# Lengths ahead of the projection, weights ahead of the copies, in the messages stage of a graph network

### Which function is being tuned?

```python
x0, x1 = up0[snd], up1[snd]                       # projected rows of the senders
m0e = tpw[:, 0] * x0 * sh0[:, None] + tpw[:, 3] * jnp.einsum('ecx,ex->ec', x1, sh1) * inv3
m1e = tpw[:, 1][:, :, None] * x0[:, :, None] * sh1[:, None, :] + tpw[:, 2][:, :, None] * x1 * sh0[:, None, None]
msg0 = jax.ops.segment_sum(m0e, rcv, num_segments=n)
msg1 = jax.ops.segment_sum(m1e, rcv, num_segments=n)
A0 = msg0 @ W_lin0
A1 = jnp.einsum('ncx,cd->ndx', msg1, W_lin1)
vv = jnp.sum(A1 * A1, -1)                         # the lengths
B0 = Wc0[:, 0] * A0 + Wc0[:, 1] * A0 * A0 + Wc0[:, 2] * vv + Wc0[:, 3] * A0 ** 3 + Wc0[:, 4] * A0 * vv
B1 = (Wc1[:, 0] + Wc1[:, 1] * A0 + Wc1[:, 2] * A0 * A0 + Wc1[:, 3] * vv)[..., None] * A1
o0 = B0 @ WB0 + sc0
o1 = jnp.einsum('ncx,cd->ndx', B1, WB1) + sc1
```

### Which lines change?

PE now makes the lengths of group n - 1 right after the second radial part and ahead of the projection of group n + 1. ACT makes the weights of group n - 1 right after the squares, ahead of the copies of the projection and of the square root of group n + 3. No instruction is added or taken away, and DVE's and POOL's lists are the same.

```diff
 # ACT, step n
                     if 0 <= n - 1 <= EG:
                         squares(n - 1)
+                        weights(n - 1)
                     if 0 <= n + 1 < EG:
                         ups(n + 1)
                     if 0 <= n + 3 < EG:
                         act.wait_ge(stats_ready, n + 4)
                         act.activation(sd[:, (n + 3) % 4, :], mv[:, (n + 3) % 4, :, 1], ACT.Sqrt, bias=s.eps[:, 0:1]).then_inc(sd_ready, 1)
-                    if 0 <= n - 1 <= EG:
-                        weights(n - 1)
...
 # PE, step n
                         linear(n - 1)
                     if 0 <= n < EG:
                         radial(n, 1)
+                    if 0 <= n - 1 <= EG:
+                        lengths(n - 1)
                     if 0 <= n + 1 < EG:
                         pe.wait_ge(ring_empty, fills["turn", n + 1, 1] + 1)
                         mix(n + 1, "up", xt, w_up, GR)
-                    if 0 <= n - 1 <= EG:
-                        lengths(n - 1)
```

### What did one profiled run look like?

The page is one execution under the profiler, slowest core; times in us unless marked ns, Lnnn a source line. Parts: engine busy times, 40 slices in busy tenths (PEclk is TensorE's granted clock), DMA queues, the critical chain, the costliest instruction groups (busy, mean ns, idle before and its releaser), DMA issues. The chain is left out here.

```text
span 3159.0 us, 54629 instructions
## 1 busy us (share of the span) xinstructions
PE 2650.8 (84%) x18588; PEld 2378.4 (75%) x18588; DVE 2172.3 (69%) x6220; ACT 1837.8 (58%) x4038; POOL 1644.7 (52%) x1578
## 2 busy tenths in 40 slices
PE   6567499329999999999998688959989646999997
PEld 5456334129999999999998466737779635999997
DVE  5467578538777777777776577748967686566564
ACT  4446378416667666676665677739968501444443
POOL 7467637756777777777773455321111103456552
PEclk8779699659999999999999899979999868999999
DMA  8777689752132332332331333216757501111110
GB/s 260 235 227 209 198 242 240 220 187 65 55 113 59 124 129 80 122 127 84 127 127 38 126 101 109 82 60 216 242 171 243 195 0 28 35 43 48 46 40 31
DMA packets 160037, 401.32 MB, mean 127 GB/s; under 512 B 65286, under 2 KB 69526, under 8 KB 156880
## 3 DMA queue, kind: packets, MB, share of 16 engines
q1 hardware_dynamic: 64896, 182.92, 19.1%
q0 software_dynamic: 94240, 193.73, 19.1%
q10 hardware_dynamic: 624, 21.19, 1.8%
HBM read 596.38 MB, written 161.70 MB: 240 GB/s over the span
## 5 line engine op out<-in xcount | busy, mean ns | idle before, releaser
L1383 PE MATMUL bank<-moe_x_high,moe_w 128*128 128x256 f32 x2752 | 501.7, 284 | 1.9 <-DVE moe_x_low L1343 1.9
L1383 PEld LDWEIGHTS bank<-moe_x_high,moe_w 128*128 128x128 f32 x2752 | 431.7, 193 | 2.3 <-DVE moe_x_low L1343 2.3
L1395 PE MATMUL bank<-moe_w,moe_h_high 128*128 128x256 f32 x1376 | 396.7, 288 | 0.0
L1383 PE MATMUL bank<-moe_x_low,moe_w 128*128 128x256 f32 x1376 | 390.9, 284 | 0.0
L1397 PE MATMUL bank<-moe_w,moe_h_low 128*128 128x256 f32 x1376 | 389.8, 283 | 0.0
L1396 PE MATMUL bank<-moe_w,moe_h_high 128*128 128x256 f32 x1376 | 389.6, 283 | 0.0
L1244 ACT ACTIVATE moe_h_raw<-bank,moe_biases 128x256 f32<-128x256 f32 x688 | 356.8, 519 | 27.3 <-PE bank L1383 25.3
L1245 ACT ACTIVATE moe_h_high<-bank,moe_biases 128x256 fp32r<-128x256 f32 x688 | 360.7, 524 | 0.0
L1355 DVE TENSOR_TENSOR moe_h_low<-moe_h_raw,moe_h_high 128x256 fp32r<-128x256 f32 x688 | 278.1, 425 | 16.8 <-ACT moe_h_high L1245 5.1
L1383 PEld LDWEIGHTS bank<-moe_x_low,moe_w 128*128 128x128 f32 x1376 | 265.6, 193 | 0.0
L1396 PEld LDWEIGHTS bank<-moe_w,moe_h_high 128*128 128x128 f32 x1376 | 264.4, 192 | 0.0
(11 more groups left out here) (414 smaller groups left out, 7988.3 us busy)
## 6 DMA issues: line engine op xcount, KB each, us to landing
rt_rows<-scratch_X SPq DMA_DIRECT2D x40, 512.0 KB
scratch_D<-moe_zeros SPq DMA_DIRECT2D x40, 512.0 KB
ns_rows<-scratch_X SPq DMA_DIRECT2D x40, 512.0 KB, 3.7
ns_dd<-scratch_D POOLq DMA_DIRECT2D x40, 512.0 KB, 5.0
nu_rows<-scratch_X SPq DMA_DIRECT2D x40, 512.0 KB, 3.6
out<-nu_base POOLq DMA_DIRECT2D x40, 512.0 KB, 3.6
ge_whole<-in_moe_w SPq DMA_DIRECT2D x20, 512.0 KB, 6.2
rt_comp<-in_sh_row SPq DMA_DIRECT2D x80, 128.0 KB
```

Of the source, the lines that this page charges most:

```text
L1383: last = pe.matmul(bank, w1_of(k, which, c, f), xs[:, c, :], start=(c == 0 and xs is x[0] and which == 0), stop=(c == 1 and xs is x[1]))
L1395: pe.matmul(out, h[0][:, f, rows_j], w2_of(k, 0, f), start=(f == 0), stop=False)
```

### How long did it take before?

| | before |
|---|---|
| median of three runs | 3168.58 us (3164.58 to 3172.12) |
| the profiled execution, its own time | 3160.74 us |
| its span in the trace | 3159.0 us |
| PE busy, whole span | 2650.8 us (84%) |
| DVE busy, whole span | 2172.3 us (69%) |
| ACT busy, whole span | 1837.8 us (58%) |
| one step of the messages stage | 16.20 us |
| busy in that step: PE, DVE, ACT, POOL | 14.43, 12.65, 12.50, 8.70 us |

### Faster or slower?

Run time stayed within half a per cent, down by 0.39%.

| | before | after |
|---|---|---|
| median, timed together (5 runs each) | 3166.46 us (3160.29 to 3172.12) | 3152.49 us (3149.3 to 3156.36) |
| ratio after / before, 95% interval | | 0.9961 (0.995 to 0.9973) |
| the profiled execution, its own time | 3160.74 us | 3152.97 us |
| its span in the trace | 3159.0 us | 3151.2 us |
| PE, DVE, ACT busy, whole span | 2650.8, 2172.3, 1837.8 us | 2658.4, 2172.1, 1834.6 us |

The kernel is 0.39% faster, with an interval of 0.27 to 0.50%, or some 12 us. The engines do the same work; what shrank is waiting in the messages stage and, in one late step, the time of some matmuls.

A forecast was written before the change was run, and what follows sets the result against it. A loop through DVE's products, PE's output to lengths, and ACT's weights was taken to set the pace of the messages stage. Eighteen steps at 0.27 us took 4.9 us off, giving 3163.7 us, range 3158 to 3170.

The forecast's parts named there:

- the weights would be made about 1.78 us earlier: Messages stage, ACT: second weight starts at 1966.66 instead of 1968.44, weights done near 1967.4 instead of 1969.2.
- the root would end the wait in their place: Messages stage: DVE's products stand behind factors needing ACT's square root, which stands behind the projection's copies, now from 1967.72.
- eighteen steps at 0.27 us each: Messages stage: eighteen steps hold both halves of the change, each gaining 0.27 us, so 4.9 us come off.
- the root's price: Messages stage: waiting for the later root leaves the loop some 0.27 us of the weights' 1.8 us gain.
- The gain of a step with a root: Messages stage: DVE's products start near 1969.0 against 1969.30, a gain of some 0.27 us.
- The strongest way to the other side: Segment sums share the projection's banks; ACT's work slips some 0.45 us; if 0.2 us per step reaches the loop, 3172 us.

### Why was the prediction wrong?

The direction was right, and so was the mechanism; the size was not. A gain of 4.9 us was forecast, 3163.7 us with a range of 3158 to 3170; the kernel took 3152.49 us, 12 us less than before by the ratio of 0.9961. Some 2 us of the distance lie in where the forecast began: it took its 4.9 us off a median of 3168.58 us, and with two more runs the median of the kernel before is 3166.46.

The main cause: the weights, which end DVE's wait before its products, come 1.79 us earlier, because the lengths no longer stand behind the projection on PE, nor the weights behind the projection's copies on ACT. Where ACT also makes a square root for DVE in that step, the root comes 1.74 us later and ends DVE's wait in the weights' place, so that such a step gains 0.37 us (16.21 to 15.84). Where no root is made, up to the whole 1.78 us shows (1.78 and 1.20 in the two such steps). That the root is what holds it back was tested: with the root put ahead of the weights in the changed kernel, a step took 15.02 us and the kernel 3141.53 us, 0.9923 of before; with the root put early in the old order the kernel took 3167.63 us, the same as before (1.0005). Both halves of the change are needed: the lengths early on PE alone gave 3174.12 us (1.0024), the weights early on ACT alone 3193.96 us (1.0078).

Point by point:

- **That the weights would be made about 1.78 us earlier** held: 1.79 us.
- **That the root would end the wait in their place** held, and it started where it was put: 4.21 us behind the start of the two PE operations that the change swaps (lengths and projection), with 4.15 forecast. DVE first runs the reciprocal that needs the root, for the factors of a later group, and the products behind it, though their weights had been ready for 1.5 us. The Trainium skill, on the page "TensorE: Matmul & The Clock Gate", section "Architectural detail: the array is 16× 32×32, not 1× 128×128", calls the queues of ACT and DVE strictly first in, first out; the trace agrees: of the 1.49 us in which DVE sat idle ahead of the reciprocal, the weights were ready for 1.20.
- **The step that failed was the multiplication: eighteen steps at 0.27 us each.** The forecast counted every step that holds both the lengths and a projection, and took the root's price from all of them. But two of the eighteen make no root, as the root is made for a group three steps ahead. The two intervals between products that hold a projection and no root gave 1.78 and 1.20 us, 2.98 together, where 0.54 was counted.
- **The gain of a step with a root was sized at 0.27 us and was 0.37.** The terms were good: the start of the projection's second copy at 1967.72, 0.49 us from there to the root, 0.29 for the root, 0.1 until DVE sees it, 0.17 for the reciprocal and 0.2 for the small operation behind it add up to products at 1968.97, 0.33 us ahead of 1969.30; the 0.27 did not follow from them. Of the terms, DVE saw the root 0.04 us after its end, with 0.1 assumed, and went from the reciprocal to the products in 0.32 us, with 0.37 assumed. Over 15 intervals it is 5.49 us where 4.05 was counted.
- **A gain that was not forecast at all: PE's clock.** In the one full interval in which neither a root nor a projection is made, PE of the kernel before waited 2.83 us for the products and then ran at a granted clock of 0.64 (part of it at the 1.2 GHz level): its output took 3.19 us and the next product 1.58, in place of 2.05 and 1.02. With the change PE waited 0.48 us and the clock stayed at 1.00. That is 1.64 us. The kernel before with only the root moved, in which PE keeps its old order, lost as much there: 16.03 us for the interval, after the same wait of 2.83. The Trainium skill, on the page "TensorE: Matmul & The Clock Gate", section "What's actually happening" of Part 1, tells that the array's clock stands at 1.2 GHz by default and when idle, and that activity releases it to 2.4 GHz; the trace agrees in part, with the clock of 0.64 behind the wait of 2.83 us, but one interval later a wait of 3.04 us before (3.05 after) was followed by a clock of 1.00. So the 1.64 us is what this pair of executions shows; another execution may lose time in the late steps after the change as well. With the root moved early, the changed kernel and the kernel before each took 14.45 us for that later interval, in place of 12.79.
- **The strongest way to the other side**, that the segment sums would slip behind the later copies of the projection, and that this would delay the output and so the whole step, held in part. ACT's normalised rows ended 11.49 us behind the start of the two swapped PE operations, and 11.05 before, 0.44 us later with 0.45 forecast. While a root is made PE has that much to spare (0.56 us of its wait for the products is left). Without one it shows: an interval of 15.01 us in place of 14.43, and 15.02 us a step when the root was moved ahead.

The sum, by the trace: 0.40 us in the first step, 5.49 in the intervals with a root, 2.98 in the two without, 1.64 by the clock, together 10.5 us. The ratio of the timed runs gives 12.4 us with an interval of 8.5 to 15.8, which holds it. The two profiled spans differ by 7.8 us only: the last products come 11.1 us earlier after the change, but what follows them, code that the change leaves alone, took 3.3 us longer in that execution.

### What carries over to other kernels?

When work is reordered on engines that each run a list in order, look at what was already done by the time it was needed and is now pushed behind: a small instruction (here 0.3 us of a square root) that feeds another engine ahead of the work one meant to hasten takes most of the gain back, and moving it as well gave the kernel twice the gain. Count steps by kind: first and last steps lack some of the work, and there the gain can be the full one. An order on two engines is one change; either half alone made this kernel slower.

### What was not expected of the hardware?

A single wait of PE of 2.83 us was followed by 1.64 us lost to slower matmuls (the output 3.19 us in place of 2.05, at a granted clock of 0.64). It is not the length of the wait alone: in the same execution a wait of 3.04 us, one interval later, was followed by an output of 2.05 us at a clock of 1.00, while with the root moved early in the old order a wait of 3.05 us at that place was followed by an output of 2.88 us at 0.66. With the weights alone made early, PE waited 2.12 us for copies in each step with a root, and in seven of these steps, not in all, the segment sums behind it took 2.42 to 3.64 us in place of 2.02. With the lengths alone made early, a wait of 3.05 us was followed by an output of 3.78 us and an interval 2.81 us longer than before. In this stage such waits of PE, of 2.1 to 3.1 us, thus cost, besides its own length, between nothing and 2.8 us in slower matmuls; what decides it stays open.
